# Last slot and tail reordered: four up chunks, then seven down quarters, with the last tiles' quantisation shared by two engines

### What does this kernel compute?

```
x = x + xattn(layernorm(x), ctx, mask)          # one-head cross attention over 64 rows
xn = layernorm(x)
h  = silu(linear_bit(xn, w1, g1)) * linear_bit(xn, w2, g2)
out = x + linear_bit(h, w3, g3)

def linear_bit(x, w, g):
    y  = g * x * rsqrt(mean(x*x) + 1e-8)        # per row
    xq = round(y * s) / s,  s = 127 / max(|y|)  # per row
    wq = round(tanh(w / mean|w|)) * arctanh(mean|w|)   # -1, 0, 1 times a constant
    return xq @ wq.T
```

### What was edited?

The tail of each engine's program is written out anew. TensorE does the first up chunk and the first down quarter of tile 29, then up chunks 1, 2 and 3 in a row, then seven down quarters (three of tile 29, four of tile 30, with the transposition of tile 31's first half ahead of the last of them). Tile 30's sum goes to the bank R[0] in place of DN, so that it does not wait for the addition of tile 29. VectorE quantises the second half of tile 30 and the first half of tile 31, ScalarE the other two halves. VectorE does the last product with g3 (chunk 3 of tile 31) in place of GpSimd. ScalarE quantises its half of tile 30 behind the silu of chunk 1 and no longer ahead of it. The additions and copies on VectorE are put in a new order, and the copy of the third quarter of the transposed tile 31, no longer the fourth, is ScalarE's.

```diff
--- before.py
+++ after.py
@@ -271,6 +271,8 @@
         s_h_f = sem("h_f")
         s_h_sc = sem("h_sc")
         s_c3_made = sem("c3_made")
+        s_c3_dve = sem("c3_dve")
+        s_gh_last = sem("gh_last")
         s_q3_in = [sem(f"q3_in_{h}") for h in range(NHALF)]
         s_q3_ps = sem("q3_ps")
         s_q3_dve = sem("q3_dve")
@@ -304,7 +306,8 @@
             with eng.Fori(1, B - 2) as b:
                 four(b, attn=True, prep=True)
             four(B - 2, attn=True)
-            four(B - 1, last=True)
+            for j in range(TPB - 1):
+                slot(B - 1, j, last=True)
 
         def later(t, n=1):
             return not (isinstance(t, int) and t < n)
@@ -350,8 +353,8 @@
                 sp.nop(nofuse=True)
                 sp.dma_start_transpose(q12T[q][:, :, :], c12[:, :]).then_inc(s_q12_in, 16)
 
-            def transpose_3(t, h):
-                sp.wait_ge(s_c3_made, NHALF * t + h + 1)
+            def transpose_3(t, h, made=None):
+                sp.wait_ge(s_c3_made if made is None else made, NHALF * t + h + 1 if made is None else 1)
                 sp.nop(nofuse=True)
                 if later(t):
                     sp.wait_ge(s_down_ps if h else s_down_top, t)
@@ -406,8 +409,7 @@
 
             def slot(b, j, last=False, attn=False, prep=False):
                 t = b * TPB + j
-                if not (last and j == TPB - 1):
-                    transpose_12(t + 1, (j + 1) % 2)
+                transpose_12(t + 1, (j + 1) % 2)
                 for h in range(NHALF):
                     transpose_3(t - 1, h)
                 if j < 2:
@@ -422,7 +424,9 @@
                 if prep and j == 3:
                     load_ctxr(b + 2)
             batches(sp, slot)
-            for j in range(TPB - 2, TPB):
+            transpose_3(NT - 2, 0)
+            transpose_3(NT - 2, 1, made=s_c3_dve)
+            for j in range(1, TPB):
                 store(B - 1, j, NT - TPB + j)
             sp.wait_ge(s_stored, 16 * NT)
 
@@ -621,9 +625,8 @@
                 stage_h_root(t - 1, (j - 1) % NZ)
                 if ahead:
                     stage_a_mean(t + 2, (j + 2) % TPB)
-                if not (last and j == TPB - 1):
-                    quantize_12(t + 1)
-                    stage_a_worth(t + 1, (j + 1) % NZ)
+                quantize_12(t + 1)
+                stage_a_worth(t + 1, (j + 1) % NZ)
                 gain_3(t, 0, j % 2)
                 if ahead:
                     stage_a_root(t + 2)
@@ -634,7 +637,10 @@
                 if prep and j == 2:
                     attention_mean(b + 2)
             batches(pool, slot)
-            gain_3(NT - 1, 3, (NT - 1) % 2)
+            gain_3(NT - 2, 3, (NT - 2) % 2)
+            stage_h_root(NT - 2, (NT - 2) % NZ)
+            for n in range(NCH - 1):
+                gain_3(NT - 1, n, (NT - 1) % 2)
             stage_h_root(NT - 1, (NT - 1) % NZ)
 
 
@@ -808,10 +814,6 @@
                     two(x_sum if j == 2 else x_square, b + 2, 0)
                 if not (last and j >= TPB - 2):
                     stage_a_var(t + 2)
-                closing = last and j == TPB - 1
-                if closing:
-                    for h in range(NHALF):
-                        quantize_3(t - 1, h, (j - 1) % 2)
                 silu(t, 1, j % NZ)
                 if attn and j == 1:
                     attention_probT(b + 1)
@@ -823,19 +825,27 @@
                 busy = attn and j in (0, 2)
                 if not busy:
                     silu(t, 2, j % NZ)
-                if not closing:
-                    for h in range(NHALF):
-                        quantize_3(t - 1, h, (j - 1) % 2)
+                for h in range(NHALF):
+                    quantize_3(t - 1, h, (j - 1) % 2)
                 if busy:
                     silu(t, 2, j % NZ)
                 silu(t, 3, j % NZ)
                 square(t, 0)
             batches(act, slot)
-            square(NT - 1, 1)
-            for h in range(NHALF):
-                quantize_3(NT - 1, h, (NT - 1) % 2)
-            act.wait_ge(s_q3_ps, 3)
-            nc.scalar.copy(q3T[:, 3 * HB // 2:, :].rearrange("p k q -> p (k q)"), q3P[2][:, 0:CH]).then_inc(s_q3_act, 1)
+            t = NT - 1
+            silu(t, 0, t % NZ)
+            square(t - 1, 1)
+            silu(t, 1, t % NZ)
+            quantize_3(t - 1, 0, (t - 1) % 2)
+            silu(t, 2, t % NZ)
+            square(t, 0)
+            silu(t, 3, t % NZ)
+            square(t, 1)
+            act.wait_ge(s_q3_in[1], 16 * t)
+            act.wait_ge(s_h_f, t + 1)
+            nc.scalar.activation(c3[:, HALF:], gh[t % 2][:, HALF:], ACT.Copy, scale=hf[:, :]).then_inc(s_c3_made, 1)
+            act.wait_ge(s_q3_ps, 2)
+            nc.scalar.copy(q3T[:, HB:3 * HB // 2, :].rearrange("p k q -> p (k q)"), q3P[1][:, 0:CH]).then_inc(s_q3_act, 1)
 
 
         @block.vector
@@ -955,7 +965,7 @@
                 dve.wait_ge(s_gh_max, NCH * (t + 1))
                 nc.vector.tensor_reduce(hm1[:, :], hm[:, :], AX_X, ALU.max).then_inc(s_h_max, 1)
 
-            def stage_h_factor(t, z, q):
+            def stage_h_factor(t, z, q, shared=True):
 
                 dve.wait_ge(s_h_k, t + 1)
                 nc.vector.tensor_scalar(hkk[:, :], hk[:, :], asc[z][:, 1:2], None, ALU.mult).then_inc(s_h_kk, 1)
@@ -965,7 +975,7 @@
                 dve.wait_ge(s_h_a, t + 1)
                 nc.vector.reciprocal(hr[:, :], ha[q][:, :]).then_inc(s_h_r, 1)
                 dve.wait_ge(s_h_r, t + 1)
-                if later(t):
+                if shared and later(t):
                     dve.wait_ge(s_c3_made, NHALF * t)
                 nc.vector.tensor_scalar(hf[:, :], hr[:, :], hkk[:, :], QMAX * QUANTUM, ALU.mult, ALU.mult)\
                     .then_inc(s_h_f, 1)
@@ -976,12 +986,12 @@
                     dve.wait_ge(s_x2_made, t)
                 nc.vector.tensor_scalar(hsc[:, :], ha[q][:, :], wc[:, 2:3], None, ALU.mult).then_inc(s_h_sc, 1)
 
-            def result(t):
+            def result(t, bank=DN):
 
                 dve.wait_ge(s_down_ps, t + 1)
                 dve.wait_ge(s_h_sc, t + 1)
                 xt = xtile(t)
-                nc.vector.scalar_tensor_tensor(out=xt, in0=DN[:, :], scalar=hsc[:, :], in1=xt, op0=ALU.mult,
+                nc.vector.scalar_tensor_tensor(out=xt, in0=bank[:, :], scalar=hsc[:, :], in1=xt, op0=ALU.mult,
                                                op1=ALU.add).then_inc(s_x2_made, 1)
 
             def weight_abs(i, src, k, done, cut=0):
@@ -1131,18 +1141,46 @@
                 if attn and j == 1:
                     attention_x1(b + 1, 0)
             batches(dve, slot)
-            max_3(NT - 1, 3, (NT - 1) % 2)
-            stage_h_top(NT - 1)
-            stage_h_factor(NT - 1, (NT - 1) % NZ, (NT - 1) % 2)
-            worth_3(NT - 2, NT % 2)
-            result(NT - 2)
-            for i in range(3):
-                if i % 2 == 0:
-                    dve.wait_ge(s_q3_ps, i // 2 + 1)
+            t = NT - 1
+            gate(t, 0)
+            max_3(t - 1, 3, (t - 1) % 2)
+            stage_h_top(t - 1)
+            stage_h_factor(t - 1, (t - 1) % NZ, (t - 1) % 2)
+            dve.wait_ge(s_h_f, t)
+            dve.wait_ge(s_q3_in[1], 16 * (t - 1))
+            nc.vector.tensor_scalar(c3[:, HALF:], gh[(t - 1) % 2][:, HALF:], hf[:, :], None, ALU.mult).then_inc(s_c3_dve, 1)
+            gate(t, 1)
+            worth_3(t - 2, t % 2)
+            max_3(t, 0, t % 2)
+            gate(t, 2)
+            max_3(t, 1, t % 2)
+            gate(t, 3)
+            dve.wait_ge(s_hp_made, NCH * NT)
+            nc.vector.tensor_tensor(gh[t % 2][:, 3 * CH:], hp[:, 3 * CH:], g3b[:, 3 * CH:], ALU.mult).then_inc(s_gh_last, 1)
+            max_3(t, 2, t % 2)
+            dve.wait_ge(s_gh_last, 1)
+            nc.vector.tensor_reduce(hm[:, 3:4], gh[t % 2][:, 3 * CH:], AX_X, ALU.max, apply_absolute_value=True)\
+                .then_inc(s_gh_max, 1)
+            stage_h_top(t)
+            dve.wait_ge(s_c3_made, NHALF * (t - 1) + 1)
+            dve.wait_ge(s_c3_dve, 1)
+            stage_h_factor(t, t % NZ, t % 2, shared=False)
+            dve.wait_ge(s_h_f, t + 1)
+            dve.wait_ge(s_q3_in[0], 16 * t)
+            for i in range(2):
+                part = slice(i * CH, (i + 1) * CH)
+                nc.vector.tensor_scalar(c3[:, part], gh[t % 2][:, part], hf[:, :], None, ALU.mult).then_inc(s_c3_dve, 1)
+            result(t - 2)
+            worth_3(t - 1, (t - 1) % 2)
+            for i in range(2):
+                dve.wait_ge(s_q3_ps, 1)
                 nc.vector.tensor_copy(q3T[:, i * HB // 2:(i + 1) * HB // 2, :].rearrange("p k q -> p (k q)"),
-                                      q3P[i // 2][:, i % 2 * CH:(i % 2 + 1) * CH]).then_inc(s_q3_dve, 1)
-            worth_3(NT - 1, (NT - 1) % 2)
-            result(NT - 1)
+                                      q3P[0][:, i * CH:(i + 1) * CH]).then_inc(s_q3_dve, 1)
+            result(t - 1, R[0])
+            dve.wait_ge(s_q3_ps, 3)
```

(52 more changed lines are left out.)

### Where does the old version spend its time?

One profiled execution on the slowest core, in us unless ns is written; L12 is line 12 of the kernel. 1 busy time (PEld: TensorE's weight loads), 2 busy tenths in 40 slices (PEclk: granted clock), 3 DMA queues, 4 the chain that ended last, 5 costly groups with the idle time before them and its releaser, 6 DMA issues.

```text
span 448.5 us, 8267 instructions
## 1 busy us (share of the span) xinstructions
PE 400.5 (89%) x1870; PEld 178.8 (40%) x1870; DVE 402.2 (90%) x927; ACT 346.5 (77%) x620; POOL 339.6 (76%) x526
## 2 busy tenths in 40 slices
PE   8325696889999999999999999999999999999985
PEld 8101232334434444444344443444444434444432
DVE  5599799899899999999999999999999999999662
ACT  3677779777998699978988699869987896766651
POOL 0239888987878787888788787888788877989750
PEclk9755986999999999999999999999999999999998
DMA  6989872654874467644693368446755443446431
GB/s 260 399 300 388 297 154 40 152 91 97 199 174 91 112 160 168 151 103 103 166 199 86 95 183 184 97 112 159 181 120 118 95 92 80 111 94 96 94 71 48
DMA packets 110360, 66.41 MB, mean 148 GB/s; under 512 B 100736, under 2 KB 100864, under 8 KB 106752
## 3 DMA queue, kind: packets, MB, share of 16 engines
q1 hardware_dynamic: 110336, 66.14, 57.9%
HBM read 33.10 MB, written 8.39 MB: 92 GB/s over the span
## 4 chain that ended last, share of the span: by engine, by line
PE 56%; DVE 15%; issue 9%; ACT 9%; POOL 7%; DMA 2%; DVEq 1%; POOLq 0%; ACTq 0%; SPq 0%
PE S L1226 31%; PE DN L1255 17%; PE R L1205 3%; DVE stageB L944 2%; DVE hm L950 2%; POOL stageB L530 2%; ACT stageB L710 2%; DMA stageB<-stageB 2%; ACT prob L665 2%; ACT L665 2%; DVE wabs L990 2%; PE DN L1263 1%; PE R L1172 1%; DVE X L984 1%; POOL ser L559 1%
## 5 line engine op out<-in xcount | busy, mean ns | idle before, releaser
L530 POOL TENSOR_TENSOR stageB<-stageB,g3b 128x512 f32<-128x512 f32 x128 | 164.4, 1291 | 35.8 <-DVE stageB L944 31.2
L1226 PE MATMUL S<-W2q,q12T 128*128 128x512 f16 x512 | 135.0, 387 | 5.9 <-DVE W2q L1019 3.6
L1226 PE MATMUL S<-W1q,q12T 128*128 128x512 f16 x512 | 135.1, 387 | 2.0 <-DVE W1q L1019 1.1
L1255 PE MATMUL DN<-W3q,stageB 128*128 128x512 f16 x512 | 127.1, 383 | 2.7 <-DMA stageB<-stageB 2.1
L718 ACT ACTIVATE sg<-S,asc 128x512 f32<-128x512 f32 x128 | 86.9, 682 | 26.1 <-PE S L1226 20.8
L944 DVE TENSOR_TENSOR stageB<-sg,S 128x512 f32<-128x512 f32 x128 | 85.7, 675 | 10.0 <-ACT sg L718 7.7
L950 DVE TENSOR_REDUCE hm<-stageB 128x1 f32<-128x512 f32 x128 | 86.2, 675 | 0.2 <-POOL stageB L530 0.2
L1226 PEld LDWEIGHTS S<-W2q,q12T 128*128 128x128 f16 x512 | 50.1, 99 | 71.0 <-DVE stageB L944 6.2
L1226 PEld LDWEIGHTS S<-W1q,q12T 128*128 128x128 f16 x512 | 48.9, 99 | 70.3 <-ACT sg L718 9.9
L710 ACT ACTIVATE stageB<-stageB,hf 128x1024 f16<-128x1024 f32 x64 | 70.0, 1142 | 8.2 <-DVE hf L970 8.2
L1255 PEld LDWEIGHTS DN<-W3q,stageB 128*128 128x128 f16 x512 | 49.7, 99 | 64.6 <-issue 6.1
(11 more groups left out here) (116 smaller groups left out, 414.8 us busy)
## 6 DMA issues: line engine op xcount, KB each, us to landing
X<-in_x SPq DMA_DIRECT2D x8, 1024.0 KB, 6.0
out_x<-X SPq DMA_DIRECT2D x32, 256.0 KB, 2.8
xTs<-in_xT SPq DMA_DIRECT2D x7, 1024.0 KB, 7.3
X<-in_w1T SPq DMA_DIRECT2D x4, 1024.0 KB, 10.6
stageB<-in_w2T SPq DMA_DIRECT2D x4, 1024.0 KB, 18.5
X<-in_w3T SPq DMA_DIRECT2D x4, 1024.0 KB, 9.1
ctxr<-in_ctx SPq DMA_DIRECT2D x16, 128.0 KB, 2.9
ctxc<-in_ctx SPq DMA_DIRECT2D x8, 128.0 KB, 4.4
```

The source lines that it names most:

```text
L530: nc.gpsimd.tensor_tensor(gh[q][:, part], hp[:, part], g3b[:, part], ALU.mult).then_inc(s_gh_made, 1)
L1226: mm = nc.tensor.matmul(bank[n % 2][:, :], q12T[q][:, i * KD + k, :], w[:, n, k, :], start=(k == 0), stop=(k == KD - 1))
L1255: mm = nc.tensor.matmul(DN[:, :], q3T[:, k, :], W3q[:, k, :], start=(k == 0), stop=(k == KH - 1))
```

### What were the times without the change?

| what | value |
|---|---|
| time, median of 3 runs | 447.12 us (447.08 to 447.69) |
| profiled execution, its own time | 450.3 us |
| its span | 448.5 us |
| TensorE (PE) busy | 400.5 us, 89% |
| VectorE (DVE) busy | 402.2 us, 90% |
| ScalarE (ACT) busy | 346.5 us, 77% |
| GpSimd (POOL) busy | 339.6 us, 76% |
| up matmul, L1226, mean | 387 ns |
| down matmul, L1255, mean | 383 ns |
| silu, ScalarE L718 | 682 ns |
| gate, VectorE L944 | 675 ns |
| product with g3, GpSimd L530 | 1291 ns |
| row maximum, VectorE L950 | 675 ns |
| square, ScalarE L725 | 1052 ns |
| quantise half a tile, ScalarE L710 | 1142 ns |
| scale 128x2048 f32 to int16, VectorE L1012 (W3q) | 1278 ns |

### Did it help?

Run time stayed within half a per cent, down by 0.33%.

The kernel after takes 446.53 us (median of 15 executions, 445.81 to 446.88), the kernel before 447.69 us on the same chip (15 executions, 446.99 to 449.79). The ratio is 0.9967 [0.9957, 0.9977]: 1.5 us faster by the ratio, 1.2 us by the medians. The profiled execution of the kernel after took 446.26 us, with a span of 444.5 us.

What follows compares the result with a forecast made beforehand. One chain bounds the tail: TensorE's matmuls, tile 31's quantisation, transposition, 16 down matmuls, last addition. That addition ends at 442.9 against 445.5 us, 2.6 less at full clock; likeliest gain 2.0, giving 445.1 us, range 443.9 to 446.7.

Steps and rivals of the forecast that it cites:

- what moves onto the path: Tail: tile 30's first transpose waits for tile 29's second quarter (430.6), lands 3.1 us later at 433.7; TensorE idles 1.4 us.
- the stretch from the first quarter to the last addition: Tail after the change: tile 29's first down quarter ends at about 424.5 us, the last addition at 442.9.
- the transpositions on TensorE: Between tile 30's and tile 31's down matmuls: 16 short transpositions, put at 1.5 us.
- VectorE and ScalarE fit under TensorE's work: Tail: hf near 435.0, 1.6 us sooner; VectorE's two pieces of about 0.35, one addition and copies fit with little room.
- the term for the clock: Last 16 down matmuls: 4.87 us before at granted clock 0.51, 3.45 us at full speed after.
- the 2.6 us it took off: End of the tail: last addition at 442.9 us against 445.5 before, at full clock.
- that TensorE's new idle time costs clock: After TensorE's wait for tile 30's transpose: if the gap costs as much clock as now, 1.4 us is given back.
- the forecast 2.0: Whole kernel: the likeliest gain, in us; faster by over 0.2% had chance 0.84.
- The way to slower that the prediction named: Tail: transposes take 4.5 us, not 3.1; half clock for tile 30's quarters; adds 1.4 and 3.45, about 448.5 us; slower 0.08.

### Why was the prediction right on the direction and too high on the gain?

**The main cause.** The change shortens the tail by 1.2 us at full TensorE clock: from the end of tile 29's first down quarter (the mark) to the end of the last addition it was 19.26 us in a repeated profile of the unchanged kernel and is 18.04 us after. Before, only four down quarters stood behind the last up chunk, and TensorE then waited 0.24, 1.82 and 0.34 us (2.40 in all) for the addition and for ScalarE's two halves of tile 31. After, seven quarters stand there. The last up chunk ends 5.2 us behind the mark instead of 7.8, tile 31's row factor hf comes 2.0 us sooner (10.1 us behind it instead of 12.1), and TensorE's only wait is 1.51 us, for tile 30's DMA transpose. That is 0.9 us less waiting. The remaining 0.3 us I put down to two stops fewer of the matmul pipeline: four matmuls that are followed by others take 0.86 us and stand in the timeline with 1.03, so each stop costs an estimated 0.17 us.

**The rest of the timed gain.** By its ratio the kernel is 1.5 us faster, 0.3 more than the tail explains. The likely rest, not shown by itself, is the executions in which the old tail also lost TensorE's clock: filling its gap with eight useless matmuls took 0.26 us off the median (0.7 by the ratio) and narrowed the times from 3.0 to 0.6 us. On one chip that kernel took 447.95 us, and the kernel after with ScalarE quantising all of tile 31 took 446.74: 1.21 us less, with a tail 1.26 us shorter.

**Right: what moves onto the path.** The prediction said that the chain would leave the factors and run through tile 30's first transpose, issued at the end of tile 29's second quarter and landing 3.1 us later, with TensorE idle for 1.4 us. The trace shows the transpose taking 3.10 us and 1.51 us of idle. It put the stretch from the first quarter to the last addition at 442.9 - 424.5 = 18.4 us; it is 18.04. The largest difference is the transpositions on TensorE, 0.90 us and not 1.5. The 1.5 is about what the two groups of eight took in the profiled execution before (0.61 and 0.90, the second at a falling clock, 0.64); at full clock and between other matmuls a group takes 0.45.

**Right: VectorE and ScalarE fit under TensorE's work.** hf was forecast 10.5 us behind the mark and came 10.1 behind it. VectorE's half of tile 31 was put at two pieces of 0.35 us and took 0.88 us in all; it was ready at 434.43, and TensorE wanted it at 435.28. With tile 31's quantisation given back to ScalarE alone the kernel took 446.74 us with a tail of 18.01 us, so that part of the change brings nothing.

**Wrong in size: the term for the clock.** The prediction took 4.87 us for the last 16 matmuls before, at a granted clock of 0.51, as the cost of every execution, and counted the drop to 3.47 us into the 2.6 us it took off. That profiled execution took 450.3 us, while the timed median was 447.1 to 447.7 us. Profiled again, the unchanged kernel took 448.0 us and ran the same matmuls in 3.47 us, and its whole tail was 1.68 us shorter. The forecast difference of the tails was 20.9 - 18.4 = 2.5 us (2.6 in its own rounding); take off the 1.7 us of clock, add the 0.4 us by which the tail after came out shorter than forecast, and the 1.2 us at full clock are left. The timed gain of 1.2 to 1.5 us is under the forecast 2.0. The time of 446.53 us lies 1.4 us above the forecast 445.1, just inside the stated 443.9 to 446.7; some 0.6 us of that is the start of the sum, since the three runs it began from had a median of 447.12 and the 15 beside the kernel after one of 447.69.

**Did not happen: that TensorE's new idle time costs clock.** The prediction held this possible and took 0.6 us off its 2.6 for it. Tile 30's and tile 31's matmuls behind the idle time (1.45 to 1.51 us) ran at full speed in all four traces of this order (the first 12 of them in 2.76 to 2.78 us, the last 16 in 3.47). This and the error on the clock before partly cancelled, which is luck.

**The way to slower that the prediction named did not come.** It had the transposes at 4.5 us and TensorE at half clock for all of tile 30's quarters. In the kernel after that transpose took 3.10 us, and the longest of the ten from 380 us on 3.2. The time given for it doesn't follow from its terms either: with 1.4 and 3.45 us on top, 447.1 - 2.6 becomes 449.4 us, not 448.5.

**What the parts are worth.** Neither part gives the gain alone. The new engine shares with the old order of TensorE gave 448.15 us, no gain (ratio 0.9994 [0.9975, 1.0012]), with hf 12.1 us behind the mark as before. The new order with the old shares gave 447.23 us, 0.6 us under its neighbour of 447.80 (ratio 0.9978 [0.9961, 0.9995]); its tail was 18.84 us, only 0.4 of the 1.2 us shorter, because ScalarE, which then quantises both halves of tile 30 ahead of the silu of chunk 2, holds hf back to 11.3 us. Both together gave 446.50 us beside it (0.9964 [0.9947, 0.9982]) with a tail of 18.01. The order opens the room, and VectorE's help with tile 30 is needed to use it. VectorE's share of tile 31 is not needed. Three pieces were not tried alone: the last product on VectorE, tile 30's sum in a bank of its own (the 0.24 us wait for the addition is gone in every kernel that has it), and the quarter of tile 30 between the two transpositions.

### What carries over to other kernels?

In a tail, put independent work behind the last producer of the serial chain, so that the chain starts sooner and its latency is covered. See that the other engines can follow: here the order alone brought only 0.4 us of the 1.2, until ScalarE was relieved of half a tile. Then look for what gates the moved work itself (here a transfer of 3.1 us that could start only when the buffer had been read). Before taking a slow stretch of one profile as a cost that can be saved, compare that execution's own time with the timed median: a profile that lies 2.6 us above it may show a loss that many executions don't have. Where TensorE idles shortly before its last work, look at the spread of the times as well as at the median.

### What did the runs show of the hardware?

The same program once kept the full clock behind the same 1.82 us wait of TensorE (granted clock 1.00, 16 matmuls in 3.47 us), and once lost it: 1.00 in the eight transpositions behind the wait, 0.64 in the next eight, 0.51 (that is the 1.2 GHz level) for the 3 us that followed, then 1.00 again, and 16 matmuls in 4.87 us. The Trainium skill, "TensorE: Matmul & The Clock Gate", section "What's actually happening", says that the clock's gate follows the engine's recent activity and that the gate's phase isn't tied to the kernel's start, so that one kernel can show different counts of slow matmuls. These two traces agree in that one program showed both; where the gate's phase stood in either, they don't show.

In the executions without a trace the drop can only be inferred from their spread. With the gap filled by eight matmuls of no use the times lay within 0.6 us of each other; without them within 3.0 us; in the kernel with an idle time of 2.43 us half of the executions were some 2 us longer. The mean granted clock of each execution doesn't part them: in that kernel it was 0.954 in all six long executions and in five of the six short ones. What decides in a given execution stays open.

VectorE scaled 1024 f32 per partition to f16 in 0.81 us while ScalarE took 1.15 us for the other half at the same time:

```profile
425.83 0.81 DVE L1151 TENSOR_SCALAR stageB<-stageB,hf 128x1024 f16<-128x1024 f32 x1
425.89 1.15 ACT L716 ACTIVATE stageB<-stageB,hf 128x1024 f16<-128x1024 f32 x1 [0.84 <-DVE hf L980]
```

That is the kernel after's timeline at tile 30. From 380 us on the DMA transposes of such a half tile (128 x 1024, f16) landed in 3.0 to 3.4 us in seven of the eight traces; in the first one of the kernel before the longest took 4.5 us.
